# Statistics of one batch of x on ScalarE in two passes, and the order of sn_lo and xt_lo, in a gated attention and feed-forward block

**Profile.** One profiled execution on the slowest core, in us unless ns is written; L12 is line 12 of the kernel. 1 busy time (PEld: TensorE's weight loads), 2 busy tenths in 40 slices (PEclk: granted clock), 3 DMA queues, 4 the chain that ended last, 5 costly groups with the idle time before them and its releaser, 6 DMA issues.

```text
span 366.6 us, 6245 instructions
## 1 busy us (share of the span) xinstructions
PE 360.8 (98%) x2146; PEld 342.7 (93%) x2146; DVE 238.0 (65%) x715; ACT 169.2 (46%) x278; POOL 178.9 (49%) x116
## 2 busy tenths in 40 slices
PE   8999999998999999999999999999999999999996
PEld 8675989996999999998999999999999999999996
DVE  1388978997797646957489465894569755553401
ACT  1649885624943473425734457244654341044030
POOL 0047999159518841385506835079331880032410
PEclk9999999999999999999999999999999999999999
DMA  7999923217231660318304081133703110001103
GB/s 270 351 385 385 388 94 139 92 58 288 115 114 60 182 221 1 116 57 276 125 13 158 32 294 74 57 114 116 277 7 114 58 60 0 2 17 41 59 0 114
DMA packets 20866, 48.80 MB, mean 133 GB/s; under 512 B 2160, under 2 KB 6384, under 8 KB 20848
## 3 DMA queue, kind: packets, MB, share of 16 engines
q1 hardware_dynamic: 20528, 48.54, 37.1%
q10 hardware_dynamic: 320, 0.03, 0.1%
HBM read 40.18 MB, written 8.39 MB: 132 GB/s over the span
## 4 chain that ended last, share of the span: by engine, by line
PE 76%; DVE 8%; POOL 5%; SPq 4%; DMA 4%; ACT 1%; issue 1%; DVEq 0%
PE bank L1209 58%; PE bank L1219 8%; PE bank L1325 5%; POOL w_ext_lo L511 5%; DMA w_ext_raw<-in_w_ext_t 4%; PE bank L1295 3%; DVE x_stats L827 1%; DVE xt_lo L978 1%; DVE x L958 1%; DVE x_w L848 1%; DVE cs_lo L870 1%; DVE x_stats L964 1%; DVE cd_lo L864 1%; DVE xd_lo L854 1%; PE bank L1265 1%
## 5 line engine op out<-in xcount | busy, mean ns | idle before, releaser
L1209 PE MATMUL bank<-w_ext_hi,xt_hi 128*128 128x384 f32 (+1 forms) x384 | 131.3, 342 | 0.0
L1209 PE MATMUL bank<-w_ext_lo,xt_hi 128*128 128x384 f32 (+1 forms) x384 | 129.2, 336 | 0.0
L1209 PE MATMUL bank<-w_ext_hi,xt_lo 128*128 128x384 f32 (+1 forms) x384 | 129.2, 336 | 0.0
L1209 PEld LDWEIGHTS bank<-w_ext_hi,xt_hi 128*128 128x128 f32 x384 | 72.2, 188 | 0.4
L1209 PEld LDWEIGHTS bank<-w_ext_hi,xt_lo 128*128 128x128 f32 x384 | 72.2, 188 | 0.3
L1209 PEld LDWEIGHTS bank<-w_ext_lo,xt_hi 128*128 128x128 f32 x384 | 72.1, 188 | 0.0
L505 POOL TENSOR_TENSOR fin<-fin,resid 128x1024 f32<-128x1024 f32 x15 | 35.9, 2393 | 26.0 <-ACT fin L665 19.7
L665 ACT ACTIVATE fin<-bank,fin_shift,fin_scale 128x384 f32<-128x384 f32 (+1 forms) x45 | 25.3, 631 | 41.1 <-PE bank L1325 31.8
L482 POOL TENSOR_TENSOR cd_lo<-cd_raw,cd_hi 128x1024 fp32r<-128x1024 f32 x10 | 23.8, 2399 | 26.6 <-ACT cd_hi L604 26.6
L634 ACT ACTIVATE y<-x,x_neg_mean 128x1024 f32<-128x1024 f32 x16 | 18.5, 1156 | 33.0 <-DVE x_var L971 32.9
L499 POOL TENSOR_TENSOR resid<-x,tf_bias 128x1024 f32<-128x1024 f32 x14 | 33.3, 2401 | 0.5
(11 more groups left out here) (146 smaller groups left out, 695.0 us busy)
## 6 DMA issues: line engine op xcount, KB each, us to landing
out<-fin SPq DMA_DIRECT2D x15, 512.0 KB, 2.7
cd_raw<-in_ctx_cols SPq DMA_DIRECT2D x14, 512.0 KB, 7.1
xd_raw<-in_x_cols SPq DMA_DIRECT2D x14, 512.0 KB, 8.0
cs_raw<-in_ctx SPq DMA_DIRECT2D x14, 512.0 KB, 4.3
x_w<-in_x SPq DMA_DIRECT2D x14, 512.0 KB, 3.3
w_ext_raw<-in_w_ext_t SPq DMA_DIRECT2D x4, 768.0 KB, 13.6
w_ext_raw<-in_w_ext_t SPq DMA_DIRECT2D x2, 784.0 KB, 12.5
cd_first<-in_ctx_cols SPq DMA_DIRECT2D x4, 256.0 KB, 4.5
```

The lines of the kernel that those rows point to most:

```text
L1209: last = nc.tensor.matmul(dst, w_at(weights[a], k), m_at(moving[c], k), start=(k == 0 and (a, c) == PARTS[0]), stop=(k == steps - 1 and (a ...
```

**Timings so far.**

| what | before |
|---|---|
| time, median of 3 runs | 368.84 us (368.44 to 370.49) |
| profiled execution: its time, its span | 368.41 us, 366.6 us |
| TensorE busy | 360.8 us (98%) |
| VectorE busy | 238.0 us (65%) |
| ScalarE busy | 169.2 us (46%) |
| GpSimd busy | 178.9 us (49%) |
| granted TensorE clock, mean | 1.000 |
| ScalarE table loads | 1 |

**Task.**

```python
def layernorm(x):                     # along D, eps 1e-5
    m, v = jnp.mean(x, -1, keepdims=True), jnp.var(x, -1, keepdims=True)
    return (x - m) / jnp.sqrt(v + eps)

def attention(n, ctx):                # n = layernorm(x)
    t = einsum('oc,bcd->bod', Wt, ctx)
    p = einsum('oc,bcd->bod', Wp, n)
    g = einsum('oc,bcd->bod', Wg, ctx)
    att = group_sum(p * g)            # over a group's 32 channels and D, 8 groups
    y = einsum('goi,bgid->bgod', Wz_by_group, grouped(att * t))
    return group_norm(y) * gn_w + gn_b + ctx

x = x + tanh(g_xattn) * attention(layernorm(x), ctx)
x = x + tanh(g_ffn) * lora_moe(layernorm(x))   # base 1024x1024 + top-2 experts of rank 16
```

**Modification.** ScalarE computes batch 2's statistics of x: a pass with an accumulated sum, a copy of one column that makes the mean of it, and a pass of Square around that mean with an accumulated sum of squares. VectorE makes the variance of that sum with one small instruction. On both engines the high and low parts of sn(2) come ahead of the second pair of xt parts of batch 1. `y0[:, 0, :]` takes the unused elementwise output of the two passes.

```diff
@@ ScalarE
+            def moments(b, t):
+                unused, mean, sq = y0[:, 0, :], x_mv[:, t, 0:1], x_mv[:, t, 1:2]
+                wait_x(act, b, t)
+                act.wait_ge(xt_done, count(NQ, b - 1, 2))
+                nc.scalar.activation(unused, x_of(b)[:, t, :], ACT.Identity, accum_out=sq).then_inc(x_sum_done, 1)
+                act.wait_ge(x_sum_done, t + 1)
+                nc.scalar.activation(mean, sq, ACT.Copy, scale=1.0 / D).then_inc(x_mv_done, 1)
+                act.wait_ge(x_mv_done, count(T, b, t + 1))
+                nc.scalar.activation(unused, x_of(b)[:, t, :], ACT.Square, bias=mean, scale=-1.0, accum_out=sq)\
+                    .then_inc(x_stats_done, 1)
+                act.wait_ge(x_stats_done, count(T, b, t + 1))
...
             for t in range(T):
                 ctx_column(2, t)
+            for t in range(T):
+                moments(2, t)
             finish(0, 1)
             scale_s(2, 0)
             scale_s(2, 1)
+            sn_high(2, 0)
+            sn_high(2, 1)
             xt_high(1, 2)
             xt_high(1, 3)
-            sn_high(2, 0)
-            sn_high(2, 1)
@@ VectorE
+            def var_of_squares(b, t):
+                dve.wait_ge(x_stats_done, count(T, b, t + 1))
+                nc.vector.tensor_scalar(x_var[:, t:t + 1], x_mv[:, t, 1:2], 1.0 / D, EPS, ALU.mult, ALU.add)\
+                    .then_inc(x_var_ready, 1)
...
             for t in range(T):
-                x_stat(2, t)
-                x_scalars(2, t)
+                var_of_squares(2, t)
                 sum_inputs(2, t)
                 ctx_low_early(2, t)
             x_shifts(2)
             center_s(2, 0)
             center_s(2, 1)
+            sn_low(2, 0)
+            sn_low(2, 1)
             xt_low(1, 2)
             xt_low(1, 3)
-            sn_low(2, 0)
-            sn_low(2, 1)
```

More of the change, by code:

```diff
@@ L282, in gated_block_kernel @@
         x_mv_done = sem("x_mv_done")
+        x_sum_done = sem("x_sum_done")
         y_chain = sem("y_chain")
```

**Estimate beforehand.** The prediction took the kernel as bound by TensorE, busy 98% of the span, with one 1.38 us wait for batch 2's sn_lo. Closing it whole gave 368.84 - 1.38 = 367.46, predicted as 367.5 us, range 366.8 to 368.9.

**Outcome.** Run time stayed within half a per cent, down by 0.26%.

The changed kernel takes 367.78 us (median of 22 runs, 366.87 to 368.94), the kernel before 368.58 us beside it (22 runs). The medians lie 0.80 us apart. The ratio of the runs is 0.9974, 95% interval 0.9964 to 0.9984: by it 0.96 us or 0.26% less, with 0.6 to 1.3 us inside the interval.

What follows compares the result with a forecast made beforehand.

Steps and rivals of the forecast that it cites:

- chances: Whole kernel: faster by over 0.5% 0.17, within 0.5% 0.76, slower by over 0.5% 0.07.
- nothing else of TensorE's work changes: On TensorE: its work is untouched by the change; only its idle gap before batch 2's weighted product closes.
- sn_lo comes ahead of TensorE: Batch 2, VectorE: sn_lo ready near 84.0, TensorE at weighted at 85.19, so about 1 us to spare.
- ScalarE has room: ScalarE, idle 9.13 us before 79.64: statistics take 2.9 us per half, 5.8 us for both, from 70.5 to about 76.3.
- the displaced xt_lo harm nobody: VectorE: the xt_lo moved behind sn_lo are needed only by first_chunk, over 4 us later.
- a second table load for Square, the named way to slower: ScalarE: 1.28 us load before Exp in six batches, half reaching TensorE, giving 371.3 us; slower by over 0.5% 0.07.
- all of it carried to the end, since the trace shows no further wait of TensorE until the tail: TensorE after weighted: the whole 1.38 us reaches the end of the kernel, giving 367.46 us.
- More than 1.38 us can't come: TensorE before weighted of batch 2: the idle gap from 85.19 to 86.57 caps the gain at 1.38 us.
- The prediction took the statistics as time freed on VectorE: VectorE ahead of sn_lo: two statistics of x, 1.28 us a pair, then aggregation and scalars, leave the path.
- about 3 us were forecast: VectorE, batch 2: without the statistics there the variance is known about 3 us earlier.

**Why the prediction was right in its direction and chances, and too large in its sum.**

The forecast was a gain of 1.38 us, to 367.5 us, by far likeliest within half a per cent. Measured were 0.96 us less by the ratio (367.78 against 368.58 us, ratio 0.9974, interval 0.9964 to 0.9984), in the range of 366.8 to 368.9 and within half a per cent.

**The main cause.** TensorE, which is busy for 98% of the span, no longer stands idle for 1.38 us before batch 2's weighted product (sn times w_p), since sn_lo is there in time; about 0.7 us of what this gave was lost again at two later waits. Both parts of the change work on this one wait; the stretch that it lies in is taken from the transposes after gram to the transposes of hc, the gated expert activations of the batch before, 18.47 us long before the change: with the order alone the wait fell from 1.38 to 0.40 us (the stretch 0.71 us shorter, kernel 0.997 of before, interval 0.9945 to 0.9995), with the statistics on ScalarE alone to 0.64 us (0.38 us shorter, kernel 0.9988, interval 0.9975 to 1.0001), with both to nothing. By these stretches, one execution each, the order counts for more: it takes 1.28 us of xt_lo from the path, whereas the time that VectorE saves on statistics brought the centring of s only half a microsecond forward (83.20 against 83.70 us): the rest went into a stalled cs_lo (3.24 us instead of 1.23) and into waiting for s_scaled (1.52 us).

**What was right.** That nothing else of TensorE's work changes; that sn_lo comes ahead of TensorE (predicted near 84.0, ended 84.96 against TensorE's arrival at 85.30, so with a third of the slack that was forecast: s_scaled was to start at the end of gram, near 81.45, and started at 82.26, behind ScalarE's late copy out of the banks); that ScalarE has room (forecast 5.8 us for both halves, measured 5.4, from 70.30 to 75.67); that the displaced xt_lo harm nobody (ended 86.32, first product with xt at 89.48); and that a second table load for Square, the named way to slower, does not come: ScalarE has ten more instructions than before, all of them those of the two passes, and the profile has no new load.

**The step that failed: "all of it carried to the end, since the trace shows no further wait of TensorE until the tail".** Absence of a wait says nothing of its slack, and two places had less than what was being won. "More than 1.38 us can't come" did not hold either, as the first term shows. The terms, from the traces (the y products are the context times w_m):

- minus 1.38 us for the wait for sn_lo, and minus 0.28 us since the two y products ahead of it, from their first to weighted, took 2.83 us instead of 3.11 beside that wait. Of this 0.16 us belongs to the wait itself: the last matmul of y started 0.23 us ahead of weighted in the changed kernel and 1.77 us before, so the wait cost 1.54 us from start to start, while the idle time counts only from the end of a matmul of 0.39 us. About 0.1 us more fits a late cs_lo: before, it ended at 83.49 and the second half of the y products started at 83.55, with 0.32 us instead of 0.23 to the next matmul.
- plus 0.48 us: the first y product starts 1.27 us behind the transposes instead of 0.79. It waits until ScalarE has copied the banks out (copy ended at 82.38, product at 82.47; before, 81.33 and 82.08, so the slack was 0.75 us); that copy waits for a store, and the store for an addition on GpSimd. The addition took 3.43 us instead of 2.39, because bn_stats was what used to run beside it on VectorE, and now VectorE's sum of x, with two SBUF inputs, does. When VectorE was held until the addition was done, the addition took 2.39 us again and the 0.48 us were gone. The prediction took the statistics as time freed on VectorE, and did not ask what would then run beside GpSimd; the second half's variance was known 1.9 us earlier (78.88 instead of 80.79) where about 3 us were forecast.
- plus 0.21 us at the transposes of hc, with a wait of 0.28 us. Before, hc was ready at 99.70 for transposes that started at 99.76. Most of its chain moves with TensorE: with the order alone TensorE came 0.7 us sooner and hc was again 0.06 us ahead of it. What held it up in the changed kernel is shown by its chain of waits (start, duration, what):

```profile
89.67 5.40 DMA cs_raw<-in_ctx
...
95.10 1.16 ACT cs_hi L584 x2
...
96.28 0.44 ACT cs_hi L589
...
97.25 0.29 ACT prob L647
...
98.36 0.30 DVE hc L1032
...
98.70 0.44 PE bank L1361 x2
```

The load of batch 3's context starts when the y products are done, at 89.67 instead of 91.01, and its halves took 5.4 and 6.2 us to land, where they took 3.3 and 4.1 before. In ScalarE's list the second Exp of the gates stands behind the sum and the copy of that context, so hc comes late. With VectorE's sum of x held until GpSimd's addition was done and nothing else altered, this second wait grew from 0.28 to 0.66 us and the stretch gained only 0.09 us on the changed kernel; with the Exp also put ahead of the copy it was 0.19 us, the stretch was 1.52 us shorter than before and the kernel took 367.15 us, ratio 0.9959 (0.9941 to 0.9978). That is 1.5 us less, about the 1.54 us that the wait for sn_lo had cost; by the times alone it can't be told from 1.38 us.

The four terms add up to minus 0.97 us (-1.38 - 0.28 + 0.48 + 0.21), what the two traces differ by. That the load lands later because it now falls among transfers still under way is only argued; nothing was run for it alone. All six traces fit: begun 7.7 to 8.1 us behind the first of the four 512 KB loads (cd_raw, xd_raw) that precede it, it took 5.3 to 6.6 us to land (the changed kernel and the two runs with the addition first); begun 8.7 to 9.4 us behind it, 3.3 to 5.2 us (the kernel before, order alone, statistics alone). The DMA row of the stretch from 80 to 98 us (40 slices, tenths of busy share) fits: before, the engines had run nearly empty when the load began,

```profile
DMA  0000009799999598999999420016999992000000
```

and after they had not.

```profile
DMA  0000046999999995666999997987998642000000
```

**What to carry to other kernels.**

The idle time of the limiting engine is an estimate of what closing the gap gives, and not exact on either side: from start to start this wait cost 1.54 us where the idle time said 1.38, and 0.69 us was lost behind it. Before booking a gap whole, measure the slack of the next few things that this engine waits on, since an engine that arrives a microsecond earlier meets waits that the idle times of before don't list. The timelines of before name the candidates: here hc was ready only 0.06 us ahead of its transposes, and the copy out of the banks 0.75 us ahead of the first y product. When work is taken off VectorE, look at what moves up into its place beside GpSimd: here an operation with one SBUF input made room for one with two. Where one wait is fed by two causes, try the reordering first: here it cost no work and in the traces gave about twice what the moved statistics gave (0.71 and 0.38 us).

**What the runs showed of the hardware.**

- VectorE's two operations with two SBUF inputs (the sum of x and cs_lo) and GpSimd's addition excluded each other here, whichever came second standing still: VectorE's sum took 1.27 us at full speed and the addition 3.43 us instead of 2.39, then cs_lo 3.24 us instead of 1.23. bn_stats, with one input, ran beside the same addition with neither slowed (1.28 and 2.39 us), and the sum behind it then took 2.00 us, as it met the end of the addition. The Trainium skill says it under "SBUF — State Buffer", section "SBUF: two separate sides": "The shared pair is an **exclusive lock**, not a bandwidth split". By that rule the one that starts first holds the pair for its whole instruction, and the trace agrees: the addition starts 0.10 us behind the sum and ends at 77.87, 2.26 us after the sum's end, and cs_lo ends at 78.96, 1.09 us after that.
- Square between two Exps on ScalarE brought no table load here (one load of 1.28 us in the whole program, as before): its pass took 1.16 us over 128x1024, one of Identity 1.08 us, and each read of the accumulator 0.18 to 0.21 us.
- The two halves of the same load of context took 3.3 and 4.1 us in one kernel and 5.4 and 6.2 us in the other, started 1.34 us sooner.
